# A recommendation tower on one core: layer 2's bias by another engine, tile 2's layers moved ahead, single-item Gram products, tables split in halves

**Trace summary.** The page is one execution under the profiler, slowest core; times in us unless marked ns, Lnnn a source line. Parts: engine busy times, 40 slices in busy tenths (PEclk is TensorE's granted clock), DMA queues, the critical chain, the costliest instruction groups (busy, mean ns, idle before and its releaser), DMA issues.

```text
span 108.7 us, 2414 instructions
## 1 busy us (share of the span) xinstructions
PE 101.6 (94%) x948; PEld 82.6 (76%) x948; DVE 75.6 (70%) x125; ACT 70.8 (65%) x138; POOL 68.5 (63%) x84
## 2 busy tenths in 40 slices
PE   4999999999999999999997999989989699899991
PEld 4597686687866867768867999958979399788960
DVE  2499999999999999999804289991486410369101
ACT  4199899999999999999924557680339002337210
POOL 3786877877778887777978787777868740000000
PEclk9999999999999999999999999999999999999999
DMA  2978963768869887799822212211212110000000
GB/s 42 357 284 247 324 225 102 283 103 281 208 223 239 180 248 255 161 271 419 319 57 50 57 48 53 50 48 48 54 48 54 48 48 0 0 6 0 0 0 1
DMA packets 6282, 14.78 MB, mean 136 GB/s; under 512 B 1840, under 2 KB 1973, under 8 KB 6272
## 3 DMA queue, kind: packets, MB, share of 16 engines
q1 hardware_dynamic: 4330, 10.68, 31.2%
q0 software_dynamic: 1920, 3.94, 13.6%
q10 hardware_dynamic: 22, 0.02, 0.1%
HBM read 14.64 MB, written 0.00 MB: 135 GB/s over the span
## 4 chain that ended last, share of the span: by engine, by line
POOL 58%; PE 19%; issue 16%; DMA 4%; ACT 1%; DVE 0%; DVEq 0%; POOLq 0%
POOL gath L380 44%; POOL table L380 10%; PE bank L735 5%; PE bank L720 5%; POOL rest L385 4%; PE gram L694 4%; DMA table<-in_tbl,idx 2%; DMA idx<-in_ids_cols 2%; PE bank L730 2%; PE bank L709 2%; PE bank L679 1%; DVE h2w L603 0%; PE bank L740 0%; ACT xT L526 0%; ACT y_rows L515 0%
## 5 line engine op out<-in xcount | busy, mean ns | idle before, releaser
L380 POOL DMA_INDIRECT gath<-in_tbl,idx x45 | 48.2, 1072 | 14.4 <-issue 10.1
L669 PE MATMUL bank<-onehot,parts 128*128 128x512 f32 x176 | 44.4, 406 | 0.0
L669 PEld LDWEIGHTS bank<-onehot,parts 128*128 128x128 f32 x176 | 33.2, 194 | 7.7 <-issue 0.7
L558 DVE TENSOR_TENSOR onehot<-gram,row 128x1536 fp32r<-128x1536 f32 x22 | 37.8, 1755 | 1.6 <-PE gram L652 1.6
L694 PEld LDWEIGHTS gram<-xT 128*64 128x64 f32 x512 | 15.3, 138 | 2.5 <-ACT xT L523 1.1
L694 PE MATMUL gram<-xT 128*64 128x54 f32 x512 | 16.0, 223 | 1.1 <-ACT xT L523 0.7
L380 POOL DMA_INDIRECT table<-in_tbl,idx x15 | 14.2, 945 | 4.4 <-issue 3.4
L483 ACT ACTIVATE onehot<-distance 128x512 fp32r<-128x512 f32 x22 | 13.9, 632 | 0.7
L550 DVE TENSOR_TENSOR parts<-table,parts 128x1024 fp32r<-128x1024 f32 (+1 forms) x12 | 13.6, 1132 | 0.0
L466 ACT CAST parts<-table 128x1024 fp32r<-128x1024 f32 (+1 forms) x12 | 11.7, 971 | 2.9 <-DMA table<-in_tbl 2.3
L479 ACT ACTIVATE distance<-ids_bc,minus_row 128x512 f32<-128x512 int32 x18 | 12.9, 715 | 0.0
(11 more groups left out here) (45 smaller groups left out, 78.6 us busy)
## 6 DMA issues: line engine op xcount, KB each, us to landing
table<-in_tbl SPq DMA_DIRECT2D x11, 512.0 KB, 5.1
ids_bc<-in_ids_rows SPq DMA_DIRECT2D x9, 256.0 KB, 4.3
wp<-in_w_pairs SPq DMA_DIRECT2D x1, 768.0 KB, 7.1
gath<-in_tbl,idx POOLq DMA_INDIRECT x45, 4.2
w_sb<-in_w SPq DMA_DIRECT2D x1, 512.0 KB, 7.4
dense_qj<-in_dense_qj SPq DMA_DIRECT2D x1, 256.0 KB, 6.7
denseT<-in_dense_t SPq DMA_DIRECT2D x1, 256.0 KB, 5.2
wd<-in_w_dense_a SPq DMA_DIRECT2D x1, 256.0 KB, 5.2
```

The source lines that it names most:

```text
L380: nc.gpsimd.indirect_dma_start(gathered(t, s), None, tables[GATHERED[s]], bass.IndirectOffsetOnAxis(idx[:, t * TABLES + GATHERED[s]:t * TA ...
L558: nc.vector.tensor_tensor(onehot[:, i % 2, c, :], bcast_bank(i, "vector").unsqueeze(1).broadcast_to([P, len(chunks), BATCH]), row[:, c].un ...
L669: last = nc.tensor.matmul(dst, parts[:, i % 2, part, c * DIM:(c + 1) * DIM], onehot[:, i % 2, c, :], start=(c == 0 and part == 0), stop=(c ...
```

**Timings so far.**

| what | value |
|---|---|
| times of three runs | 110.28, 111.92, 111.98 us (median 111.92) |
| profiled execution | 110.46 us |
| its span in the trace | 108.7 us |
| busy: PE, weight loads, DVE, ACT, POOL | 94%, 76%, 70%, 65%, 63% |
| chain that ended last | POOL 58%, PE 19%, issue 16%, DMA 4% |
| granted TensorE clock | full in all 40 slices |

**Task.**

```python
e = jnp.stack([tbl_0[ids[:, 0]], ..., tbl_25[ids[:, 25]]], axis=1)
combined = jnp.concatenate([dense_features[:, None, :], e], axis=1)   # 512 x 27 x 128
interactions = jnp.einsum('bfd,bgd->bfg', combined, combined)
z = jnp.concatenate([dense_features, interactions[:, iu, ju]], axis=1) # iu, ju = triu_indices(27, k=1)
h = jnp.concatenate([z, r_dense_features], axis=1)
h = jnp.maximum(h @ W_top1 + b_top1, 0.0)    # 607 -> 512
h = jnp.maximum(h @ W_top2 + b_top2, 0.0)    # 512 -> 256
y = h @ W_top3                               # 256 -> 1
```

**Modification.**

- Casts and subtractions of a table are made in two halves for every table (before, only for table 0), each half beside its half of the marks; TensorE waits for one half at a time.
- Layer 2's bias is added by VectorE from a copy in all partitions for tiles 0 to 2. For tile 3 it stays a matmul, moved up ahead of tile 3's last group.
- Layer 2 of tile 2, and the dense part of layer 1 ("heads") of tile 3, stand ahead of tile 3's last group; each group of tile 3 stands one or more steps later than before. The last two groups of tile 3 use PSUM of the Gram region.
- The Gram products of tile 3 take one item each (32 columns of weights, 27 moving columns, four places of 32 output partitions) instead of two; twice as many matmuls, and the copies to `stage` read half as many elements.

```diff
+FINE = (LATE_TILE,)
+BIAS_BY_TENSOR = (LATE_TILE,)
...
-def cast_pieces(i):
-
-    return HALVES if i == 0 else 1
+def halves_of(t):
+
+    return 1 if t in FINE else 2
 
 
 def cast_number(i, piece):
 
-    return sum(cast_pieces(k) for k in range(i)) + piece
+    return HALVES * i + piece
...
-    steps += [("cast", 1, 0), ("mark", 1, 0), ("low", 1, 0), ("mark", 1, 1)]
+    steps += [("cast", 1, 0), ("mark", 1, 0), ("low", 1, 0), ("cast", 1, 1), ("mark", 1, 1), ("low", 1, 1)]
...
-            steps.append(("cast", n, 0))
+            steps += [("cast", n, 0), ("cast", n, 1)]
...
-            steps += [("bcast", n), ("mark", n, 0), ("low", n, 0), ("mark", n, 1)]
+            steps += [("bcast", n), ("mark", n, 0), ("low", n, 0), ("mark", n, 1), ("low", n, 1)]
...
-    def last_layer1(t):
-        parts = range(len(PARTS_OF_H1[t]))
-        return [("head", t, part) for part in parts] + [("layer1", t, part) for part in parts]
-
-    steps += gram(0, 0) + take(1) + gram(0, 1) + take(1) + gram(0, 2) + gram(0, 3) + [("sum",)]
-    steps += moves(0) + grams(1)
-    steps += moves(1) + layer1(0) + take(4) + [("layer2", 0)] + grams(2)
-    steps += take(2) + moves(2) + layer1(1) + take(1) + [("layer2", 1)] + layer1(2) + take(1)
+    def heads(t):
+        return [("head", t, part) for part in range(len(PARTS_OF_H1[t]))]
+
+    def products(t):
+        return [("layer1", t, part) for part in range(len(PARTS_OF_H1[t]))]
+
+    steps += gram(0, 0) + take(1) + gram(0, 1) + take(1) + gram(0, 2) + gram(0, 3) + [("sum",)] + moves(0)
+    steps += grams(1) + moves(1) + layer1(0) + take(4) + [("layer2", 0)] + grams(2)
+    steps += moves(2) + layer1(1) + take(1) + [("layer2", 1)] + take(1) + layer1(2) + [("layer2", 2)] + take(1)
+    steps += [("bias", 3)] + heads(3) + take(1)
     steps += [("group_rest", *steps[-1][1:])] + grams(3) + moves(3)
-    return steps + [("layer2", 2)] + last_layer1(3) + [("layer2", 3), ("turn",)]
+    return steps + products(3) + [("layer2", 3), ("turn",)]
...
+def late_group(s):
+    return s[0] == "group" and s[1] == LATE_TILE and s[2] >= len(GROUPS) - 2
+
+
+def first_touches():
+
+    touched = [("layer1" if s[0] == "head" else "layer2", *s[1:]) if s[0] in ("head", "bias") else s for s in STEPS]
+    return list(dict.fromkeys(s for s in touched if s in USE))
...
-    for s in USES:
-        if early_group(s):
-            bank_of[s] = ("early", (s[1] * len(GROUPS) + s[2]) % 2)
...
+            bank_of[s] = ("gram", (s[1] * len(GROUPS) + s[2]) % 2)
...
-            sp.dma_start(b2_row[:], b2).then_inc(b2_loaded, 16)
+            sp.dma_start(b2_bc[:], b2.broadcast_to([P, H2])).then_inc(b2_loaded, 16)
...
+            n = halves_of(t)
+            return (stage[:, t % 2, 0:n, vectors, first_quad:first_quad + quads],
+                    gram[u // 2][:, u % 2, 0:quads * n * FEATURES].rearrange("p (q j c) -> p j c q", j=n, c=FEATURES
                                                                              )[:, :, slots, :])
...
+                    before_relu = bank_at(s)[:, 0:H2]
+                    if t not in BIAS_BY_TENSOR:
+                        if t == 0:
+                            dve.wait_ge(b2_loaded, 16)
+                        before_relu = h2[:]
+                        nc.vector.tensor_tensor(h2[:], bank_at(s)[:, 0:H2], b2_bc[:], ALU.add).then_inc(biased, 1)
+                        dve.wait_ge(biased, t + 1)
+                    nc.vector.scalar_tensor_tensor(out=h2w[:], in0=before_relu, scalar=0.0, in1=w3_bc[:],
...
-                            piece = c // (CHUNKS // HALVES)
-                            if piece < cast_pieces(i):
-                                pe.wait_ge(parts_ready, cast_number(i, piece) + 1)
+                            pe.wait_ge(parts_ready, half + 1)
...
+                    if late_group(s):
+
+                        pe.wait_ge(staged, len(UNITS) * t)
...
-                        for half in range(2):
-                            items = xT[:, t, first_quad + q, 2 * half:2 * half + 2, :]
+                        for j in range(0, 4, n):
+                            items = xT[:, t, first_quad + q, j:j + n, :]
                             last = nc.tensor.matmul(
-                                gram[u // 2][64 * half:64 * half + 64, u % 2,
-                                             q * 2 * FEATURES:(q + 1) * 2 * FEATURES],
+                                gram[u // 2][32 * j:32 * (j + n), u % 2, q * n * FEATURES:(q + 1) * n * FEATURES],
                                 items, items[:, :, 0:FEATURES], start=True, stop=True)
                     last.then_inc(gram_full, 1)
+                elif s[0] == "bias":
+                    pe.wait_ge(b2_loaded, 16)
+                    pe.wait_ge(ones_ready, 1)
+                    for engine in evicted_by(FREED_WITH[("layer2", s[1])]):
+                        wait_evicted(engine, FREED_WITH[("layer2", s[1])])
+                    nc.tensor.matmul(bank_at(("layer2", s[1]))[:, 0:H2], ones[:], b2_bc[0:1, :], start=True, stop=False)
...
-                        pe.wait_ge(b2_loaded, 16)
-                        pe.wait_ge(ones_ready, 1)
-                    nc.tensor.matmul(dst[:, 0:H2], ones[:], b2_row[:], start=True, stop=False)
                     for part, blocks in enumerate(PARTS_OF_H1[t]):
 
                         wait_evicted(evicted_by(("layer1", t, part))[0], ("layer1", t, part))
                         for c in blocks:
                             last = nc.tensor.matmul(dst[:, 0:H2], h1T[:, t % 2, c, :], w2_sb[:, c, :],
-                                                    start=False, stop=(c == H1 // P - 1))
+                                                    start=(c == 0 and t not in BIAS_BY_TENSOR),
+                                                    stop=(c == H1 // P - 1))
```

More of the change, by code:

```diff
@@ L196, in early_group @@
     return s[0] == "group" and s[1] * len(GROUPS) + s[2] < EARLY_GROUPS
+def late_group(s):
[3 more added lines that the diff above has]
+    return list(dict.fromkeys(s for s in touched if s in USE))
 def plan_banks():
     bank_of, ring = {}, 0
-    for s in USES:
-        if early_group(s):
-            bank_of[s] = ("early", (s[1] * len(GROUPS) + s[2]) % 2)
+    for s in first_touches():
+        if early_group(s) or late_group(s):
+            bank_of[s] = ("gram", (s[1] * len(GROUPS) + s[2]) % 2)
         else:
@@ L208, in plan_banks @@
     emptied_by, holder = {}, {}
-    for s in USES:
+    for s in first_touches():
+        if late_group(s):
+            continue
         if bank_of[s] in holder:
@@ L257, in build @@
         w2_sb = sb("w2_sb", [P, H1 // P, H2])
-        b2_row = sb("b2_row", [1, H2])
+        b2_bc = sb("b2_bc", [P, H2])
         ones = sb("ones", [1, P])
@@ L261, in build @@
         h1T = sb("h1T", [P, 2, H1 // P, P])
+        h2 = sb("h2", [P, H2])
         h2w = sb("h2w", [P, H2])
@@ L272, in build @@
         pick_ready = sem("pick_ready")
-        bcast_full = sem("bcast_full")
+        bcast_full = {"scalar": sem("bcast_full_for_scalar"), "vector": sem("bcast_full_for_vector")}
         ids_bc_loaded = [sem(f"ids_bc_loaded{i}") for i in range(NOH)]
@@ L304, in build @@
         ones_ready = sem("ones_ready")
+        biased = sem("biased")
         y_turned = sem("y_turned")
@@ L391, in unit_columns, with overlay_mask @@
             first_quad, quads = UNITS[u]
-            return (stage[:, t % 2, :, vectors, first_quad:first_quad + quads],
-                    gram[u // 2][:, u % 2, 0:quads * 2 * FEATURES].rearrange("p (q j c) -> p j c q", j=2, c=FEATURES
+            n = halves_of(t)
+            return (stage[:, t % 2, 0:n, vectors, first_quad:first_quad + quads],
+                    gram[u // 2][:, u % 2, 0:quads * n * FEATURES].rearrange("p (q j c) -> p j c q", j=n, c=FEATURES
                                                                              )[:, :, slots, :])
-        def overlay_mask(columns, quads):
+        def overlay_mask(columns, halves, quads):
             n = columns.stop - columns.start
-            return overlaid[:, columns].unsqueeze(1).unsqueeze(3).broadcast_to([P, 2, n, quads])
+            return overlaid[:, columns].unsqueeze(1).unsqueeze(3).broadcast_to([P, halves, n, quads])
         def bcast_bank(i, engine):
@@ L414, in cast_columns @@
         def cast_columns(i, piece):
-            n = CHUNKS * DIM // cast_pieces(i)
+            n = CHUNKS * DIM // HALVES
             return slice(piece * n, piece * n + n)
@@ L423, in moves @@
                 yield (pairs[32 * k:32 * k + 32, t % 2, :, QUADS * j:QUADS * j + QUADS],
-                       stage[32 * j:32 * j + 32, t % 2, j % 2, BLOCKS * k:BLOCKS * k + BLOCKS, :])
+                       stage[32 * j:32 * j + 32, t % 2, j % halves_of(t), BLOCKS * k:BLOCKS * k + BLOCKS, :])
         def pair_slots(s, first_tile, tiles):
@@ L470, in _ @@
                         if i < SCALAR_SPREADS:
-                            act.wait_ge(bcast_full, i + 1)
```

(19 more changed lines are left out.)

**After the run.** New time over old: 1.017, so slower.

| what | before | after |
|---|---|---|
| time, median | 110.36 us (7 more runs beside the three of above, 10 in all) | 112.55 us (10 runs) |
| ratio of the times, 95% interval | | 1.017 [1.014, 1.020] |
| profiled execution, its span | 110.46 us, 108.7 us | 112.22 us, 110.4 us |
| mean granted clock of TensorE | 1.0 | 0.969 |

The change makes the kernel 1.7% slower.

The account below looks back on a forecast made before the run. From tile 3's Gram products to the end, TensorE's own order was taken to set the time before the change. Layer 2's end moving from 105.8 to 107.55 us added 1.75 us to 111.4: 113.1 us, range 110.9 to 115.2.

Parts of the forecast that it names:

- Start of tile 3's Gram products, +0.8 us for work moved ahead: TensorE before tile 3's Gram products: 3.44 us of work enters, 2.63 us leaves; they start about 0.8 us later, near 93.75.
- Gram products between 3.9 and 7.9 us, 5.9 as the middle: Tile 3's Gram products, 256 records for 128: 3.9 us if pitch halves, 7.9 if issue keeps it; estimate 5.9.
- Copies uncovered: products start 3.1 us after the Gram products end: Behind tile 3's Gram products: unhidden staging 0.75 us, moves 2.23 us plus a tenth; layer 1 products start near 102.7.
- The last products of layer 1 take 2.89 us: Tile 3's last layer 1 products on TensorE: starting near 102.7 instead of 100.33, they take 2.89 us.
- Bias off the path, 0.62 us: After the last layer 1 products: layer 2 follows without its 0.62 us bias, some 1.93 us, ending at 107.55.
- Halved casts and subtractions, zero: VectorE and ScalarE, each table: a little extra cost, put at zero because the marks run ahead of TensorE by more.
- Base of 111.4 us: Whole kernel before the change: average of its three earlier times, 111.4 us, from which the forecast starts.
- its rise of 1.75 us: End of layer 2: 107.55 us after the change against 105.8 before, 1.75 us more.
- break-even at a Gram stretch of 3.9 us: Tile 3's Gram products: if the pitch halves, the new order merely breaks even, at about 111 us.

**Why the time came out near the forecast, and what was wrong on the way.**

**The main cause of the loss is the granted clock.** The change moves layer 2 of tile 2 and the dense part of tile 3's layer 1 ahead of tile 3's last group, so nothing is left for TensorE while tile 3's Gram results are staged and moved. The clock falls to 1.2 GHz near 97.7 us, after a gap of 2.26 us and 0.6 us of work; it stays there while TensorE stands idle for 3.1 us, and tile 3's layer 1 products take 4.46 us instead of 2.89. That is 1.57 of the 2.2 us lost. Shown by experiment: with 14 useless transposes in the idle time and nothing else altered, the clock fell at the same place but was full again in time, these products took 2.94 us, and the ratio to the kernel before fell from 1.017 to 1.0055. With two-item Gram products put back there was no gap, and the idle 3.4 us alone brought the clock down: the products took 4.57 us. The Trainium skill, TensorE: Matmul & The Clock Gate, section "What's actually happening", states these two levels and that an idle TensorE falls to the lower; the trace agrees, with 0.50 granted in the idle stretch and 1.00 again from about 104.7 us.

**The second cause is a gap inside the single-item products, most likely a wait for instructions.** With single-item products alone in the old kernel the gap was there (2.16 us) and the kernel took 111.0 us, 0.6 above before, in the two executions of four whose clock stayed full; with two-item products put back in the changed kernel it vanished and the ratio was 1.009 instead of 1.017. The gap made the Gram stretch 1.25 us longer than before (5.19 instead of 3.94), although the faster pitch won 1.2 us. With 64 instructions put in ahead, it came exactly 32 matmul records (each with its weight load: 64 instructions) earlier. The old order, which has 14 matmul records fewer ahead of the Gram products, had it after 192 records, the new one after 177. So it stands at one place of the program, after 957 or 958 matmul records. The queue for instructions brought 16 KB at a time here; in the changed kernel one such transfer lies inside the Gram products and another behind them (window 93 to 99 us: DMA share in 40 slices, and the queue):

```profile
DMA  0000000050000000000000000000000000040000
...
q8 instruction: 2, 0.03, 2.6%
```

The first starts near 94.3 us and takes 1.4 us (4.4% of the time of 16 engines in the window 94 to 96 us), and TensorE resumes at 97.13, 1.4 us after it has landed. In all five traces with the gap such a transfer lands near 95.5 to 95.9 us and TensorE resumes 1.4 to 1.5 us later. The Trainium skill, Advanced Engine Details and Errata, section "ISA Cache", says that instructions are held in lines of 16 KB, 256 instructions, and that there are only two lines. By that rule, as an estimate, the 128 loads with their matmuls of one line are used up in about 1.4 us at the pace measured here (10.6 ns for each record, 1.87 / 177), and in 3.9 us at the pace of two-item products (31 ns). The trace agrees with the size of the transfer. That the gap is a wait for just that transfer is inferred from this, the fixed place and the steady 1.4 us, since no record says so. Nor did two-item products run over the place of the gap: their kernels end before it, but for the one with 26 transposes added, which reached it at 123 ns a record and had no gap.

Point by point:

- *Start of tile 3's Gram products, +0.8 us for work moved ahead.* Counted from tile 0's Gram products it was +0.51 us. Right in kind: both waits for gathers vanished and 2.63 us of work and waits left.
- *Gram products between 3.9 and 7.9 us, 5.9 as the middle.* Measured 5.19 us, and that it lies near the middle is luck. The pitch fell from 31 to 10.6 ns, by more than half, below the lower bound, so 256 records are worth only about 2.7 us; the gap of 2.26 us was not in the forecast at all. The bound took the pitch to halve at best with the columns. The products also went to four places of output partitions instead of two; that this made the rest of the difference is not shown, since no run changed the one without the other.
- *Copies uncovered: products start 3.1 us after the Gram products end.* Measured 3.14 us. Right.
- *The last products of layer 1 take 2.89 us.* This is the main step that failed: they took 4.46 us at half the clock. The forecast saw that TensorE would idle for 3 us, and took its speed after that as given.
- *Bias off the path, 0.62 us.* It went, and the stretch from these products to the end of layer 2 became 0.82 us shorter.
- *Halved casts and subtractions, zero.* Neither shown nor refuted. The first table's products took 4.72 us in the changed kernel and 5.77 us in a run that is identical up to there, and this spread of 1.05 us hides anything smaller.
- *Base of 111.4 us.* Over ten runs the kernel before took 110.36 us; the forecast stood 1.0 us too high there, and its rise of 1.75 us was too small against 2.19 of the medians. The two partly cancelled and left it 0.55 us too high.

So 113.1 us against 112.55 is a near hit of the sum more than of its terms, and in part luck: it had neither the gap nor the clock. What the new order is worth without either loss was also measured: two-item products and a busy TensorE gave 1.0025 [0.998, 1.007], break-even. The forecast put break-even at a Gram stretch of 3.9 us, by small products of half the pitch; this run had 3.94 us by two-item products.

Left open: how the clock and the gap share the rest in each execution. Filling the idle time was worth 1.1% with single-item products and 0.6% with two-item ones, but the intervals are too wide to say that the two act on each other. Nor does each execution pay the same: with two-item products the mean clock stayed at 1.0 in two of ten, and single executions of two variants with the order of the changed kernel had these layer 1 products at 4.76 and 5.49 us. Why the first table's products vary between 4.60 and 5.77 us was not tried.

**What to carry to other kernels.**

Before moving work ahead of a dependent chain, ask what TensorE does while that chain drains: here the first 3.3 us of work behind an idle stretch of 3.1 us ran at half the clock, which cost 1.57 us. If no real work can stand there, cheap useless matmuls can be worth it (1.1% here). Where matmuls are made smaller and more numerous, count instructions as well as columns: a burst of 512 loads and matmuls at 10.6 ns a pair most likely outran its supply and stood 2.26 us, longer than the 1.2 us that the faster pitch had won.

**What the runs showed of the hardware.**

- Float32 products of 32 x 27 columns that go in turn to four places of 32 output partitions ran at 10.6 ns a record up to the gap (1.87 us for 177), those of 64 x 54 in two places at 31 ns (3.94 us for 128).
- The fall of the clock need not come in the idle time. With two-item products TensorE idled from 96.93 to 100.30, was granted the full clock until 101.0 and the half one after that, with work already running.
- Useless transposes of 128 columns held the clock or brought it back. 26 of them behind the two-item products took 3.06 us at the full clock throughout; 14 behind the single-item products started at the half clock (0.50 from 98.1 to 101.0 us), and it was full from 101.34 on.
